# Last column of a graph aggregation: row products on an identity product of the running sum

**Profile.** How to read it: one execution, slowest core, us unless ns; L and a number is a source line. 1 busy time by engine, 2 the same in 40 slices (tenths; PEclk the granted TensorE clock), 3 DMA queues, 4 the chain that set the end, 5 groups by cost and what they waited for, 6 DMA issues and landing times.

```text
span 858.0 us, 21210 instructions
## 1 busy us (share of the span) xinstructions
PE 719.0 (84%) x8649; PEld 615.1 (72%) x8649; DVE 750.3 (87%) x1138; ACT 550.2 (64%) x987; POOL 84.4 (10%) x83
## 2 busy tenths in 40 slices
PE   0665888788786799999989998789999999999992
PEld 0545888677686798899878897567777777777761
DVE  3898999999999877888799889799999999999946
ACT  0368667878667677677967686655555565555645
POOL 2773000000100000000010101100000000000003
PEclk9975999999999799999999999999999999999996
DMA  7221000000000000000100000000000000000003
GB/s 191 57 53 29 2 2 2 1 2 2 1 2 2 1 2 1 17 1 2 32 16 2 2 1 2 1 2 2 3 1 0 0 0 0 0 0 2 2 1 77
DMA packets 15642, 10.94 MB, mean 13 GB/s; under 512 B 3026, under 2 KB 14427, under 8 KB 15566
## 3 DMA queue, kind: packets, MB, share of 16 engines
q1 hardware_dynamic: 11578, 6.85, 3.0%
q0 software_dynamic: 2080, 1.69, 0.8%
q10 hardware_dynamic: 1908, 1.32, 0.6%
HBM read 7.43 MB, written 2.40 MB: 11 GB/s over the span
## 4 chain that ended last, share of the span: by engine, by line
DVE 42%; PE 40%; ACT 8%; issue 6%; DMA 2%; POOL 1%; DVEq 0%; SPq 0%; ACTq 0%
DVE hot L1241 19%; PE ps L808 13%; PE ps L659 11%; DVE score_bufs L1258 10%; PE ps L759 6%; PE ps L797 5%; DVE nb L1370 3%; ACT score_bufs L1004 2%; PE ps L644 2%; DMA xs<-in_x_dram 1%; DVE stats L1304 1%; ACT xs L1016 1%; ACT arena L990 1%; DVE xa L1435 1%; ACT L1004 1%
## 5 line engine op out<-in xcount | busy, mean ns | idle before, releaser
L659 PE MATMUL ps<-nb,score_bufs 125*125 125x129 f32 x2500 | 322.3, 284 | 65.0 <-DVE score_bufs L1258 64.2
L659 PEld LDWEIGHTS ps<-nb,score_bufs 125*125 125x125 f32 x2500 | 298.5, 194 | 82.2 <-DVE score_bufs L1258 68.8
L1241 DVE TENSOR_TENSOR hot<-edge_pairs,iota 128x3200 f16<-128x3200 bf16 (+1 forms) x252 | 319.3, 1310 | 12.9 <-PE ps L644 10.8
L1004 ACT ACTIVATE score_bufs<-ab,nb 125x625 f32<-125x625 f32 x250 | 198.0, 819 | 48.3 <-PE ps L659 47.4
L1258 DVE TENSOR_TENSOR score_bufs<-score_bufs,arena 125x625 f32<-125x625 f32 x250 | 194.1, 801 | 31.6 <-ACT score_bufs L1004 30.7
L1081 ACT COPY arena<-ps 125x500 f32<-125x500 f32 (+1 forms) x175 | 85.8, 537 | 80.2 <-PE ps L797 79.8
L808 PE MATMUL ps<-arena,hcur 125*128 125x500 f32 (+1 forms) x322 | 134.8, 545 | 0.2 <-ACT arena L1081 0.2
L980 ACT CAST arena<-ps 125x450 uint8<-125x450 f32 x189 | 86.2, 538 | 61.9 <-PE ps L644 61.9
L990 ACT ACTIVATE arena<-ps 125x450 f32<-125x450 f32 x189 | 88.7, 526 | 49.8 <-PE ps L759 49.8
L759 PEld LDWEIGHTS ps<-nb,hot 128*128 128x128 f16 x3150 | 91.5, 96 | 20.1 <-issue 13.4
L577 POOL TENSOR_TENSOR rstd<-veps,minus_half 125x5 f32<-125x5 f32 (+2 forms) x22 | 31.0, 1409 | 738.2 <-DVE nmean L1338 738.2
(11 more groups left out here) (133 smaller groups left out, 391.8 us busy)
## 6 DMA issues: line engine op xcount, KB each, us to landing
xs<-in_x_dram SPq DMA_DIRECT2D x1, 1400.0 KB
out_dram<-so SPq DMA_DIRECT2D x6, 224.0 KB
hot<-in_x_dram SPq DMA_DIRECT2D x3, 280.0 KB
arena<-in_dst_dram SPq DMA_DIRECT2D x2, 350.0 KB
arena<-in_src_dram SPq DMA_DIRECT2D x1, 350.0 KB
edge_numbers<-arena ACTq DMA_DIRECT2D x1, 350.0 KB
arena<-in_edge_weight_dram SPq DMA_DIRECT2D x1, 350.0 KB
edge_weight_parts<-arena ACTq DMA_DIRECT2D x1, 350.0 KB
```

What stands on the lines that cost most here:

```text
L659: last = pe.matmul(ps[0:P, SUM_BANK[c] + k // 3, (k % 3) * (D + 1):(k % 3 + 1) * (D + 1)], SC[n % RING][:, k * P:(k + 1) * P], nbl[:, r, 0 ...
L1004: nc.scalar.activation(SC[n % RING], ab[:, j * JC:(j + 1) * JC], ACT.Sigmoid, bias=NB[l][:, r, B:B + 1]).then_inc(B_s, 1)
L1241: return nc.vector.tensor_tensor(to.rearrange("q w (v u) -> q w v u", u=2), at.rearrange("q (w u) -> q w u", u=2).unsqueeze(2).to_broadcas ...
```

**Starting point.**

| what | value |
|---|---|
| time, median of 3 runs | 861.31 us (859.64 to 861.53) |
| profiled execution: time / its span | 859.77 us / 858.0 us |
| busy share: TensorE, VectorE, ScalarE, GpSimd | 84%, 87%, 64%, 10% |
| chain that ended last: VectorE, TensorE, ScalarE | 42%, 40%, 8% |
| first bankful of output reaches VectorE | 834.57 us |
| granted TensorE clock, 835 to 840, 840 to 845, 845 to 850 us | 1.00, 0.94, 0.50 |
| TensorE busy in 835 to 840, 845 to 850 us | 4.14 us, 1.79 us |

**Task.**

```python
h = features @ kernel
msgs = edge_vals[:, None] * h[edge_col]
out = jax.ops.segment_sum(msgs, edge_row, num_segments=features.shape[0])
return jax.nn.relu(out + bias)
...
x = _layernorm(x + _L1_gnn_ref(x, L1_gnn_kernel, L1_gnn_bias, edge_weight, src, dst), axis=-1)
```

**Modification.** In the last column each block of 125 nodes gets two products into the same bank: the sum so far (`accT`, stationary) times the identity, and on top of it the turned block (stationary) times `h` (128 columns moving). The result has nodes on the partitions at once. The column products of that column, VectorE's sums of it, and the transposes of `accT` are gone.

```diff
-            def back(q):
-                pe.wait_ge(C_add, LAST * 7 + q + 1 + FREE_ADD)
+            def rows(q):
+
+                pe.wait_ge(C_tev, LAST * 14 + q + 1 + FREE_TEV)
+                pe.wait_ge(C_add, (LAST - 1) * 7 + q + 1 + FREE_ADD)
                 if q == 0:
+                    pe.wait_ge(C_h, LAST + 1)
                     pe.wait_ge(C_ev, LAST * 15 + 3 * LAST_G + FREE_CEV)
                 elif q >= 3:
                     pe.wait_ge(y_ok, q - 2)
                 for r in span(q):
-                    last = pe.transpose(ps[0:P, BACK_BANK[q % 3], (r % PER_BANK) * D:(r % PER_BANK + 1) * D], accT[:, r * P:(r + 1) * P], ident[:])
+                    to = ps[0:P, BACK_BANK[q % 3], (r % PER_BANK) * D:(r % PER_BANK + 1) * D]
+                    pe.matmul(to, accT[:, r * P:(r + 1) * P], ident[:], start=True, stop=False)
+                    last = pe.matmul(to, WT[0][:, r, :], hcur[:, LAST % 2, 0, :], start=False, stop=True)
                 last.then_inc(C_back, 1)
 
             for kind, a, b in behind_items(1):
                 if kind == "turn":
                     turn(LAST % 2, a, b, LAST * 15 + 3 * LAST_G + FREE_CEV, LAST * 14 + a, TURN_BANK[a % 2])
                 else:
-                    product(LAST, LAST % 2, a, 1, LAST * 14 + a + 1 + FREE_TEV)
-                    if a >= 2:
-                        back(a - 2)
-            back(BANKFULS - 2)
-            back(BANKFULS - 1)
+                    rows(a)
...
-            for q in range(BANKFULS + 1):
-                if q < BANKFULS:
-                    add(LAST, q)
-                if q:
-                    dve.wait_ge(C_back, q)
-                    output_of(dve, q - 1, ps[0:P, BACK_BANK[(q - 1) % 3], 0:len(span(q - 1)) * D], y_mark, y_marked)
+            for q in range(BANKFULS):
+                dve.wait_ge(C_back, q + 1)
+                output_of(dve, q, ps[0:P, BACK_BANK[q % 3], 0:len(span(q)) * D], y_mark, y_marked)
```

**After the run.** About level: a run takes 0.27% more time than it did.

The changed kernel took 863.28 us (median of 8 runs, 861.73 to 865.97), the kernel before 860.89 us (8 runs, 859.64 to 862.2). The ratio is 1.0027, 95% interval 1.0014 to 1.004: slower by 0.27%. The ratios in this text are the recorded ones; the quotient of two medians can differ from them by about 0.1%. The profiled execution of the changed kernel has a span of 862.8 us against 858.0 us.

What follows compares the result with a forecast made beforehand. One chain bounds the end: TensorE's last column until 834 us, then VectorE's bankfuls, each normalised by ScalarE. Savings against a later last turn left +0.3 us, the clock 0.2: 861.8 us, 8 times in 10 between 860.0 and 863.7.

Steps and rivals of the forecast that it cites:

- The saving: Start of output: VectorE gets its first bankful at about 832.4 instead of 834.57 us; 2.19 us between aggregates instead of 2.77.
- 16 records of TensorE for a bankful, 1.8 us: Output rows on TensorE: two full f32 products per block make 16 records a bankful, 1.7 to 2.2 us, taken as 1.8.
- The last turn behind five bankfuls of rows: ScalarE copies all turned blocks before normalising; last copy ends at 841.7 against 838.50 us, third aggregate 1.65 us late.
- The three shorter periods that follow: VectorE's chain up to the sixth aggregate: three periods without sums give back 0.58 + 0.58 + 0.19 = 1.35 us.
- TensorE's low clock for the sixth bankful: TensorE idles about 4 us before it, may run at granted 0.50; adds up to 0.8 us, 0.2 counted.
- The sum: Whole end of the kernel: +0.3 us left by the chain terms, plus 0.2 counted for the clock; 861.8 us predicted.
- The way to the other side, 4.7 us faster: Output: ScalarE's order costs less, VectorE runs unhindered from 832.4; 856.6 us. Chance of over 0.2% faster: 0.10.

Runs made afterwards that it cites:

- the repeat: The changed kernel, source unchanged, timed again beside the kernel before on another chip: 862.9 us (12 runs) against 862.15 us (17 runs), ratio 1.0005.

**Why the prediction was right: the saving was made and given back.**

The prediction was 861.8 us, 0.5 us more than the 861.31 us then known, with 860.0 to 863.7 as its range; the changed kernel took 863.28 us. The output is finished in seven bankfuls, each of four blocks of 125 nodes (the last has one block). The main cause of the outcome, slower by 0.3% in the first comparison and by 0.05% (interval from 0.11% faster to 0.22% slower) in the second, is that the nearly 5 us saved on VectorE's chain were given back by a queue that the change didn't touch: ScalarE copies all seven turned (transposed) bankfuls before it normalises the first bankful of output, and the new row products push the last turn back. With ScalarE's two jobs interleaved and nothing else altered, the changed kernel took 857.13 us, 0.5 to 0.6% under the kernel before; with TensorE's low clock mended, or its wait, but that order left, it stayed level with before (861.72 and 862.08 us against 862.34). The Trainium skill, page "PSUM — Partial Sum Buffer", section "Engine vs sequencer instructions", says that the queues of ScalarE, VectorE and GpSimd are strictly first in, first out. The trace agrees: the deviation was ready at 840.18 us, and ScalarE, idle for 1.62 and 1.29 us before its last two copies, started the normalisation only at 845.6.

Step by step, with times from a common mark where two traces are compared, the start of ScalarE's copy that releases the last column's first turn (828.51 us before, 832.54 after):

- **The saving: right.** A first bankful about 2.2 us earlier was forecast; it came 2.07 us earlier (3.99 against 6.06 us after the mark). Without the sums a bankful takes VectorE 2.2 us, as forecast.
- **16 records of TensorE for a bankful, 1.8 us: right.** The rows of a bankful took 1.77 us and the turn between two 0.43. Two products of the program per block are four records in the trace. With ScalarE's order mended VectorE never waited for them, but only just: both engines then took 2.2 us for a bankful.
- **The last turn behind five bankfuls of rows: right, and the core of it.** Forecast for the end of its copy were 841.7 us, which is 13.2 us after the mark; measured 13.15. VectorE's third aggregate, which waits for the first normalised bankful, was forecast 1.65 us later than before, and came 1.55 us later (14.79 against 13.24). Moving the turns forward on TensorE, with ScalarE's program untouched, took VectorE's wait there from 4.8 to 0.4 us and brought the kernel to 858.61 us, 0.3 to 0.4% under before.
- **The three shorter periods that follow: right.** 1.35 us were to come back up to the sixth bankful; without the wait below the rows give 1.26 (7.92 us before, 7.58 - 0.92 = 6.66 after).
- **TensorE's low clock for the sixth bankful: right mechanism, too small.** "Up to 0.8, of which I count 0.2" was the term; VectorE stood 0.92 us for the bankful, which took 3.8 us at the granted 0.50 behind 4.11 us of idle TensorE. Kept busy with products that nobody reads, TensorE stayed at 1.00 and the stretch from the mark was 1.09 us shorter; with the wait ahead of that bankful moved up to the moment its bank is read, it was 0.99 us shorter.
- **The sum: 0.5 us slower; the traces show 0.77, in the repeat 0.73, and that near a match is partly luck.** To ScalarE's last end the terms as measured give 1.55 - 1.26 + 0.92 = 1.21 us, because of the clock's term. The way from there to the end of the span, which the prediction did not name, happened to be 0.44 us shorter than in the trace of the kernel before.
- **The range and the chances.** The range held the 863.28 us with 0.4 us to spare. But the likeliest class was wrong by the first comparison: "within 0.2%" had a chance of 0.70, and the ratio was 1.0027. The repeat's 1.0005 falls within. The mechanism accounts for 0.8 to 1.2 us of the 2.4; most of the rest is that the kernel before measured 860.89 us in those 8 runs and 862.34 and 862.15 us in larger samples. The prediction named no scatter ahead of the last column, where the mark moved by 4.3 us between traces.
- **The way to the other side, 4.7 us faster, if ScalarE's order cost less: this is what interleaving brought.** From the mark to the end it was 4.77 us shorter than before, to ScalarE's last end 4.56.

**What to carry to other kernels.**

When work is moved to another engine, look for a third engine that serves both stages in a fixed order: its queue, not the two engines in the change, can decide. Write its program's order beside the new arrival times of its inputs, and move a ready job ahead of one whose input now comes late. And look at what TensorE does behind a wait: here, idle for 4.1 us, it ran its next bankful at half the granted clock, and a wait off the chain came onto it at double length.

**What the runs showed that was not expected.**

- The clock was the whole price of the wait ahead of the sixth bankful: filling 4.2 us of idle time with useless f32 products and having no such wait at all both brought ScalarE's last end to 25.44 us after the mark, 1.02 us sooner.
- Time from ScalarE's last end to the end of the span was not constant: 3.80 us in the changed kernel, 4.24 before (858.0 - 853.76), 4.45 with the turns early. A gain of 0.65 us was lost in it, and no run shows why.
- Traces of kernels with the same code ahead of the last column reach it between 828.2 and 832.5 us. A difference of 0.77 us is read from a common mark better than from medians of 8 runs, and best up to an instruction ahead of the last transfers: there it is 1.21 us, and with the repeat's trace 1.22.
